# Second layer's attention: when the keys are loaded, and how wide the scores near the diagonal are stored

## The edit

The keys of a head are loaded two heads ahead, after the store of the bias rows and before the store of the second half of the windows; before, they were loaded one head ahead, at the start of the round, before the transfer of the maxima. Each half of the windows is stored by four transfers, one for each 32 partitions, of 160 columns each; before, by one transfer of all 256 columns. The band that is read back lies at columns r to r + 127 of row r, so quarter k needs columns 32k to 32k + 159. The waits count the larger number of transfers.

```diff
@@ store_windows, gather_band
                 sp.wait_ge(window_made, UT * head + 4 * half + 4)
                 if half == 0:
                     after(sp, band_loaded, 16 * (head - 1))
-                sp.dma_start(rel["band_skewed"][head % 2][:, us, :], windows[j][:, us, :]).then_inc(windows_stored[j], 16)
+                for quarter in range(4):
+                    rows, xs = slice(QUAD * quarter, QUAD * (quarter + 1)), slice(QUAD * quarter, QUAD * quarter + P + QUAD)
+                    sp.dma_start(rel["band_skewed"][head % 2][rows, us, xs], windows[j][rows, us, xs]).then_inc(windows_stored[j], 16)
 
             def gather_band(head):
-                sp.wait_ge(windows_stored[head % NW], 32 * (head // NW + 1))
+                sp.wait_ge(windows_stored[head % NW], 128 * (head // NW + 1))
@@ the loop of SyncE
             for head in range(HB + 1):
-                if 0 < head < HB - 1:
-                    keys(head + 1)
                 if head > 0:
                     place_max(head - 1)
                     gather_band(head - 1)
@@
                 if head + 2 < HB:
                     store_bias(head + 2)
+                    keys(head + 2)
                 if head < HB:
                     store_windows(head, 1)
@@ keep_window, on ScalarE
-                    after(act, windows_stored[head % NW], 32 * (head // NW))
+                    after(act, windows_stored[head % NW], 128 * (head // NW))
```

## The program it belongs to

```python
MRP = 64                       # 2 * MRP + 1 distances
dist = r[None, :] - r[:, None]
idx = jnp.clip(dist, -MRP, MRP) + MRP
rk, rv = embK[idx], embV[idx]
...
logits = jnp.einsum('bhqd,bhkd->bhqk', q, k) + jnp.einsum('bhqd,qkd->bhqk', q, rk)
w = jax.nn.softmax(logits, axis=-1)
out = jnp.einsum('bhqk,bhkd->bhqd', w, v) + jnp.einsum('bhqk,qkd->bhqd', w, rv)
return out @ Wo.T + bo
```

## The kernel as it stood

| | |
|---|---|
| median of 3 runs | 890.91 us (888.02 to 891.31) |
| profiled execution | 887.1 us, span of its slowest core 885.4 us |
| spans of all cores | 879.3 to 885.4 us |
| second layer's attention | about 340 to 620 us of the span |
| busy, whole span | PE 763.0 us (86%), DVE 611.6 (69%), ACT 569.2 (64%), POOL 288.1 (33%) |
| DMA, 300 to 580 us | 52.93 MB, mean 189 GB/s |

### Profiler output for the unedited kernel

One profiled execution on the slowest core, in us unless ns is written; L12 is line 12 of the kernel. 1 busy time (PEld: TensorE's weight loads), 2 busy tenths in 40 slices (PEclk: granted clock), 3 DMA queues, 4 the chain that ended last, 5 costly groups with the idle time before them and its releaser, 6 DMA issues. The chain is left out here.

```text
span 885.4 us, 18196 instructions; the slowest of 8 cores (879.3 to 885.4 us)
## 1 busy us (share of the span) xinstructions
PE 763.0 (86%) x6665; PEld 440.6 (50%) x6665; DVE 611.6 (69%) x1064; ACT 569.2 (64%) x1129; POOL 288.1 (33%) x467
## 2 busy tenths in 40 slices
PE   4699999999986268999999889999739959999857
PEld 2453333333334126555555555555527737777645
DVE  4577888888715838878887878685146757888834
ACT  5657787787774354888887878788615545555412
POOL 1540000000000343454455444442101157787400
PEclk9899999999996678899999999899959989999959
DMA  2212345544100456666776667743000132222100
GB/s 73 82 54 81 112 112 151 160 129 134 50 7 1 149 148 191 186 192 200 234 197 188 191 201 202 194 151 103 2 24 10 30 97 63 57 57 55 30 1 6
DMA packets 117362, 95.24 MB, mean 108 GB/s; under 512 B 20945, under 2 KB 104889, under 8 KB 117273
## 3 DMA queue, kind: packets, MB, share of 16 engines
q1 hardware_dynamic: 113129, 92.79, 36.2%
q10 hardware_dynamic: 4144, 1.30, 0.7%
HBM read 56.18 MB, written 37.52 MB: 106 GB/s over the span
## 5 line engine op out<-in xcount | busy, mean ns | idle before, releaser
L1309 DVE TENSOR_REDUCE l_att_negmax<-psum 128x1 f32<-128x1024 f32 x128 | 156.7, 1225 | 46.3 <-PE psum L1217 46.2
L1365 ACT ACTIVATE l_att_probsT<-psum 128x512 f32<-128x512 f32 x256 | 148.9, 598 | 39.6 <-PE psum L1239 38.0
L757 DVE TENSOR_REDUCE l_att_negmax<-psum 128x1 f32<-128x1024 f32 x128 | 156.8, 1225 | 4.4
L820 ACT ACTIVATE l_att_probsT<-psum 128x512 f32<-128x512 f32 x156 | 94.5, 609 | 23.3 <-PE psum L617 22.9
L1239 PE MATMUL psum<-l_att_qb,l_att_kb 75*128 75x512 bf16 x256 | 97.5, 384 | 0.5 <-ACT l_att_probsT L1365 0.3
L755 DVE TENSOR_TENSOR psum<-psum,l_att_bias 128x256 f32<-128x256 f32 (+1 forms) x128 | 52.6, 411 | 62.4 <-PE psum L593 42.3
L1255 PE MATMUL psum<-l_att_probsT,l_att_v 128*32 128x256 f32 x1024 | 81.6, 391 | 0.3 <-issue 0.2
L1217 PE MATMUL psum<-l_att_ka,l_att_qa 72*128 72x512 bf16 x256 | 76.6, 380 | 0.6 <-ACT l_h L1042 0.6
L608 PE MATMUL psum<-ident,l_att_windows 128*128 128x128 f32 x256 | 59.6, 295 | 18.0 <-DMA l_att_q<-l_att_max_rows 14.1
L2563 ACT ACTIVATE l_probs<-psum,l_negmax 128x1024 f32<-128x1024 f32 x32 | 35.7, 1116 | 58.4 <-DVE l_negmax L2442 58.4
L832 ACT ACTIVATE l_att_windows<-psum,l_att_negmax 128x256 f32<-128x256 f32 (+1 forms) x128 | 60.5, 473 | 17.2 <-DVE l_att_negmax L757 17.1
(11 more groups left out here) (406 smaller groups left out, 1629.7 us busy)
## 6 DMA issues: line engine op xcount, KB each, us to landing
l_att_bias<-l_bias_scratch SPq DMA_DIRECT2D x32, 512.0 KB, 7.6
l_band_scratch<-l_att_windows SPq DMA_DIRECT2D x32, 512.0 KB, 4.8
l_bias_scratch<-l_att_bias_rows SPq DMA_DIRECT2D x16, 512.0 KB, 7.3
l_att_band<-l_band_scratch SPq DMA_DIRECT2D x16, 512.0 KB, 5.8
l_bias_scratch<-l_fill SPq DMA_DIRECT2D x8, 384.0 KB
l_band_scratch<-l_fill SPq DMA_DIRECT2D x8, 384.0 KB
l_att_qa<-l_q_dram SPq DMA_DIRECT2D x16, 144.0 KB
l_att_ka<-l_k_dram SPq DMA_DIRECT2D x16, 144.0 KB
```

The source lines that it names most:

```text
L757: nc.vector.tensor_reduce(negmax[head % 2][:, u:u + 1], flat, AX.X, ALU.max, negate=True).then_inc(maxed, 1)
L820: nc.scalar.activation(probsT[n % NP][:, half * CH:(half + 1) * CH], turned_bank[half], ACT.Exp).then_inc(probs_ready[half], 1)
L1309: nc.vector.tensor_reduce(negmax[j][:, u:u + 1], score_bank[s % 2].rearrange("p a n -> p (a n)"), AX.X, ALU.max, negate=True).then_inc(max ...
L1365: nc.scalar.activation(probsT[s % NP][:, h * CH:(h + 1) * CH], turned_bank[h], ACT.Exp).then_inc(probs_ready[h], 1)
```

## A guess before measuring

TensorE was taken to set the pace in the second layer's attention, its one transfer wait being for the maxima (14.1 us). Counting 11 us gained and nothing from smaller stores, 890.9 - 11 = 880 us, range 872 to 890.

## Measured

Run time went down by 2.6%.

The changed kernel takes 867.5 us (median of 4 runs, 866.95 to 870.21), the kernel before beside it 891.1 us: a ratio of 0.9736, 95% interval 0.9686 to 0.9786. Some timed runs, here and in the experiments, were slowed on one die; the ratios and intervals leave them out.

A forecast was written before the change was run, and what follows sets the result against it.

The forecast's parts named there:

- TensorE's wait for the maxima's rows goes, nearly all of 14.1 us: Second layer's attention: with the keys moved, maxima land before TensorE needs them; nearly all 14.1 us (12 waits) goes.
- the keys were said to move some 7 us later in the round: Second layer's attention: keys' loads go some 7 us later, behind the bias store, a whole round ahead of use.
- TensorE's busy time, said to be up to 18.9 us of 20: Second layer's attention: TensorE sets the pace, busy 18.4 to 18.9 us of every 20, VectorE 15 to 17.
- The maxima wait behind the keys: Second layer's attention: 6 KB of maxima wait behind 288 KB of keys issued just ahead, needing about 4 us.
- The smaller stores give nothing on top; their DMA time is off the path: Window stores of 640 bytes a row instead of 1,024: no gain beyond the keys' move.
- Eleven us for the wait, since some of it returns elsewhere: Of 14.1 us of waiting, 11 us counted as gain; some wait returns where ACT and VectorE hand over tiles.
- The way to the other side: quarters that cost time of their own, and maxima that queue behind them, some 899 us: Quarter stores spread badly or cost fixed time; waits grow 0.5 us in each of 16 heads, about 899; slower 0.07.

## Looking back

### Why the prediction was wrong in size, and right in direction

**The main cause.** Before, 288 KB of keys were issued at the start of each round, ahead of everything that the compute engines wait for, in the one queue that carries all transfers. They moved at 48 to 82 GB/s, with one or two tenths of the DMA engines busy, and held up the transfers behind them. With the keys' move alone the kernel took 874.5 us beside 889.1 on one chip and 875.7 us on another; by the ratios to the kernel before, 0.9824 and 0.9854, that is 13 to 16 us. The stores by quarters on top of it brought 9.4 us more on one chip (875.7 to 866.3). Together they make 23.6 us, from 891.1 to 867.5. Part of it came through TensorE's clock, which fell to half less often once the waits were gone.

Figures of waits, clock and stage below are means of the eight cores in one profiled execution of each kernel; the stage is the fifteen rounds from the first to the last transfer of the maxima in the second layer's attention, 267.9 us before and 250.1 us after.

- *TensorE's wait for the maxima's rows goes, nearly all of 14.1 us.* Right: that wait was 13.6 us in the mean of the eight cores and is zero after. The maxima land about 2.7 us after their issue, not 5.3. Two readings on the way were off without bearing on this: the keys were said to move some 7 us later in the round, and went from 2.1 us ahead of the maxima's issue to 9.7 us behind it, 11.8 us; and TensorE's busy time, said to be up to 18.9 us of 20, is 18.8 at most in the rows.
- *The maxima wait behind the keys.* Right, but told too narrowly. With the maxima issued ahead of the keys, and the keys otherwise left, their wait was zero as well, and the kernel took 889.2 us beside 889.1 for the kernel before: TensorE waited for the band (14.7 us) and the queries (4.7 us) instead, and GpSimd for the bias. Not the order of two transfers counts, but that the keys leave the part of the round in which four others are awaited. The Trainium skill, "DMA: Bandwidth & Descriptors", section "Why a DMA increments its semaphore by 16 and not by 1", says that a transfer is spread over the largest number of engines, up to 16, that divides the outermost dimension on both sides. The keys are read as 3 copies of 24 rows into 72 partitions, for which that rule gives an estimate of 3 engines of 16, or 0.19. The trace agrees, with DMA shares of 0.13 and 0.24, 0.19 together, in the two microseconds in which the keys' packets run all but alone.
- *The smaller stores give nothing on top; their DMA time is off the path.* This step failed. It was argued from a trace in which the wait for the maxima hid nearly all later ones. With only the keys moved, TensorE still waited 7.0 us, mostly for the queries behind the store, and was at half clock for 6.4 us; with the narrower stores as well, on the same chip, it waited 1.2 us and was never at half clock. The stores were worth 9.4 us (875.7 to 866.3), and are most of the 12.6 us that the forecast lacks.
- *Eleven us for the wait, since some of it returns elsewhere.* The term was mis-sized by leaving out the clock. TensorE's waits for transfers did fall by 11.4 us, from 14.9 to 3.5, but its time at half clock (1.2 of 2.4 GHz) fell too, from 18.8 us to 4.7. A least-squares fit over the eight cores of seven profiled executions of these kernels and their variants puts the stage at 245.0 us + 0.99 for each us of waiting + 0.41 for each us at half clock, within 0.6 us (root mean square). By it the clock gave an estimated 5.8 us and the waits 11.3 us of the 17.8 us by which the stage got shorter. With the waits filled by idle matmuls and all transfers as before, TensorE was at half clock for 0.9 us, and the stage was 7.7 us shorter, which the matmuls, 15.5 us of work in place of 12.9 us of waits, can't have given. By the medians of the timed runs that kernel gained only 3.1 us, 886.0 against 889.1, with a ratio of 0.9969 (0.9927 to 1.0011), so the timed runs alone do not show it. The Trainium skill, "TensorE: Matmul & The Clock Gate", section "HAM oscillation — how this bites in real kernels", says that waits for transfers send TensorE back to the low clock and that the work after them pays for it. The trace agrees with that, but not with the length: the waits told there are of about 3 to 5 us, and here the clock fell among waits of 2.6 us at most.
- *The way to the other side: quarters that cost time of their own, and maxima that queue behind them, some 899 us.* This is not what the change does, but it is real and far larger than I had priced it: with the quarters alone, and the keys in their old place, the kernel took 925.7 us, a ratio of 1.0427. I had looked at the transfers; it was the issue. Six issues ahead of the maxima (four of the store, two of the keys) delayed theirs by 0.99 us a round (0.05 before), TensorE's waits rose from 14.9 to 31.4 us and its time at half clock from 18.8 to 58.0 us: 16.5 us more of waiting made the stage 32.0 us longer and cost 37 us of time (925.7 beside 889.1). In the whole change, where the keys' two issues are no longer between the store and the maxima, the same stores delay the maxima by only 0.12 us.

Left open: some 6 us of the 23.6, since the stage of the profiled executions is 17.8 us shorter and their slowest core 16.9 us (885.4 to 868.5), while the medians of the timed runs are 23.6 us apart; and whether the narrower store helps by its bytes or by its cut.

### What to carry to other kernels

Where many transfers share one queue, a wait in the profile names the transfer that happened to come last, not the one that is in the way: find the slow one with few DMA engines busy, and move it to where nothing behind it is awaited. Before calling a second saving worthless, ask which wait comes next once the first is gone. The two halves of this change were worth +37 us alone (stores) and -15 us alone (keys), and -23.6 us together, so halves of a change in a shared queue can't be added up.

### What the runs showed of the hardware

- A microsecond of waiting for a transfer on TensorE lengthened the stage (the fifteen rounds named above) by 0.99 us, and each microsecond at half clock by another 0.41 us, as fitted over 56 stages of 245 to 311 us. Waiting brings low clock with it, but not in proportion: with 14.9 us of waits TensorE was at half clock for 18.8 us, with 31.4 us for 58.0, and with 19.4 us, in the kernel with the maxima issued ahead of the keys, for 10.7, which is why that kernel was no slower than the one before (stage 268.2 and 267.9 us).
- The clock fell to half in stretches of the stage of the kernel before in which no matmul waited for a transfer for more than 2.6 us at a time, on all eight cores. In two profiled executions of the changed kernel it did not fall to half in this stage on four and on all of the eight cores.
- In the second of these two executions two cores of one die were granted 0.81 of the clock for 108 and 110 us of the stage. They needed 256.0 and 255.3 us for it, the other six 246.3 us in the mean: about 9 us, or 0.09 us for each us at 0.81.
- SyncE's issue of a quarter's store of 80 KB took 0.44 us in the median (1,024 issues of the changed kernel, 0.30 to 2.7 us), that of a whole store of 512 KB 0.36 us (256 issues of the kernel before, 0.36 to 1.9 us): no cheaper for being smaller.
